# A fused perceiver layer: scale columns, roundings and one softmax moved off VectorE, with new orders and banks

### What does this kernel compute?

```python
x = x + xattn(layernorm(x), ctx, mask, ...)   # 16 heads of 16, 257 keys, masked; gate = sigmoid(rmsnorm(x) @ wg.T)
x = x + attn(layernorm(x), w_qkv, w_proj, q_gain)   # 16 heads, 4 kv heads, rope, causal, 32 positions
x = x + ffn(layernorm(x), w1, w2, w3)

def act_quant(x):
    scale = 127.0 / clip(max(abs(x), -1), 1e-5)
    return clip(round(x * scale), -128, 127) / scale
def ffn(x, w1, w2, w3):                       # hidden width 704
    h = silu(act_quant(x) @ wq(w1).T) * (act_quant(x) @ wq(w3).T)
    return act_quant(h) @ wq(w2).T
```

### What was edited?

In all tiles three 128x1 columns (zs, kap, osc) are computed by GpSimd instead of VectorE. For the last tiles, ScalarE takes two roundings (xi, hb), the masked keys (kbd) and a masked half of the attention output (oe), and in step 16 GpSimd does the subtraction and the scaling of the self-attention softmax. The mask row at the start goes from GpSimd to VectorE. The five lists of steps and some banks are new; the first score step stands ahead of two key projections, the GATE step of tile 15 stands just behind the last cross-attention products, and 5 extra matmuls run ahead of a wait (OWN) where the step has first waited for its bank. There are 252 extra matmuls by SPARE and OWN, 245 before by SPARE.

```diff
+LATE = TILES
 BANK = {
-    ... "B_wo": (1,), ... "FS0": (2,), "TT2": (3,), "TT3": (6,), "FS1": (0,), "FS2": (1,),
-    "S1": (5, 3, 2, 4), "S2": (2, 5, 1, 0), "K00": (2,), "K01": (5,),
+    ... "B_wo": (5,), ... "FS0": (6,), "TT2": (0,), "TT3": (2,), "FS1": (6,), "FS2": (6,),
+    "S1": (5, 3, 4, 2), "S2": (5, 2, 1, 0), "K00": (5,), "K01": (1,),
 SCHEDULE = { "pe": { "first": [
-            (0, "K", 0, 0), (0, "K", 0, 1), (0, "S", 0), (0, "V", 1), ...
+            (0, "S", 0), (0, "K", 0, 0), (0, "K", 0, 1), (0, "V", 1), ...
 ...
-            (15, "C_y"), (15, "D_pj"), (15, "PV", 2), (15, "PV", 3), (16, "D_QT"), (16, "B_O"), (16, "D_kT"),
-            (15, "GATE"), (16, "D_S"), (16, "C_xT"), (16, "B_oT"), (16, "C_z", 0), (16, "B_wo"), ...
+            (15, "C_y"), (15, "D_pj"), (15, "PV", 2), (15, "PV", 3), (15, "GATE"), (16, "B_O"), (16, "D_kT"),
+            (16, "D_QT"), (16, "D_S"), (16, "C_xT"), (16, "B_oT"), (16, "C_z", 0), (16, "B_wo"), ...
 SPARE = {
-    (16, "B_xT", 0): 18, (16, "B_qkv", 0): 8, (16, "D_PV", 0): 10, (16, "D_yT", 0): 3, (16, "C_hT", 0): 15,
-    (16, "C_y", 0): 4, (17, "D_kT", 0): 1, (17, "D_S", 0): 4, (17, "C_xT", 0): 32, (17, "C_z", 0): 5,
-    (17, "C_z", 2): 9, (17, "D_PV", 0): 9, (17, "D_yT", 0): 3, (17, "C_hT", 0): 19, (17, "C_y", 0): 10,
-    (18, "C_xT", 0): 37, (18, "C_z", 0): 5, (18, "C_hT", 0): 51, (18, "C_y", 0): 2,
+    (16, "D_S", 0): 4, (16, "C_z", 2): 3, (16, "B_xT", 0): 8, (16, "B_qkv", 0): 11, (16, "D_PV", 0): 25,
+    (16, "D_yT", 0): 3, (16, "D_pj", 0): 7, (17, "D_S", 0): 5, (17, "C_xT", 0): 30, (17, "C_z", 0): 5,
+    (17, "C_z", 2): 9, (17, "D_yT", 0): 8, (17, "C_hT", 0): 24, (17, "C_y", 0): 10, (18, "C_xT", 0): 37,
+    (18, "C_z", 0): 5, (18, "C_hT", 0): 49, (18, "C_y", 0): 4,
 }
+OWN = { (16, "B_O"): 5 }
 # GpSimd
-            pool.wait_ge(L_mask, 16)
-            g.tensor_scalar(mrow[:, :], mask8[:, :], 1.0, -NEG, ALU.subtract, ALU.mult).then_inc(W_mb, 1)
+                    elif k == "D_ks":
+                        g.tensor_scalar(zs[:, :], amc[:, :], rs2[:, :], fk[:, 0:1], ALU.mult, ALU.mult).then_inc(C_po, 1)
+                        g.tensor_scalar(kap[:, :], zs[:, :], zs[:, :], fk[:, 3:4], ALU.mult, ALU.mult).then_inc(C_po, 1)
+                    elif k == "C_osc":
+                        g.tensor_scalar(osc[:, :], hmc[:, :], fk[:, 2:3], 1.0, ALU.mult, ALU.mult).then_inc(C_os, 1)
+                    elif k == "D_s3":
+                        g.tensor_tensor(sc2, sc2, mx2[:, :].unsqueeze(2).to_broadcast([P, BT * KV, S]),
+                                        ALU.subtract).then_inc(B_s3, 1)
+                    elif k == "D_p3":
+                        g.tensor_tensor(pr2, pr2, rd2[:, :].unsqueeze(2).to_broadcast([P, BT * KV, S]),
+                                        ALU.mult).then_inc(B_p3, 1)
 # ScalarE
+                    elif k == "B_comb":
+                        sc.activation(fl(oe), ops[:, :, 0:S], ACT.Copy, scale=tab[:, C_EVEN:C_EVEN + 1]).then_inc(B_oe, 1)
+                    elif k == "D_kT":
+                        for j in range(2):
+                            last = sc.activation(kbd[:, :, j, :], xb("D_kT")[:, 0:P].rearrange("p (b k) -> p b k", b=BT), ACT.Copy,
+                                                 scale=mj[:, j:j + 1])
+                        last.then_inc(B_kbd, 1)
+                    elif k == "D_xi":
+                        sc.activation(xi[:, :], xf[:, :], ACT.Copy, bias=MAGIC, scale=qsc[:, :]).then_inc(C_st, 1)
+                    elif k == "C_hb":
+                        to = FH if i == END else FF
+                        sc.activation(hb[:, 0:to], hb[:, 0:to], ACT.Copy, bias=MAGIC, scale=hsc[:, :]).then_inc(C_q, 1)
+                        if i == END:
+                            sc.activation(hb[:, FH:FF], hb[:, FH:FF], ACT.Copy, bias=MAGIC, scale=hsc[:, :]).then_inc(E_h, 1)
 # VectorE
+            v.tensor_scalar(mrow[:, :], mask8[:, :], 1.0, -NEG, ALU.subtract, ALU.mult).then_inc(W_mb, 1)
-                    nxt(v.tensor_scalar(xi[:, :], xf[:, :], qsc[:, :], MAGIC, ALU.mult, ALU.add), 7)
+                    if i + 2 < LATE:
+                        nxt(v.tensor_scalar(xi[:, :], xf[:, :], qsc[:, :], MAGIC, ALU.mult, ALU.add), 7)
-                            v.tensor_scalar(hb[:, 0:to], hb[:, 0:to], hsc[:, :], MAGIC, ALU.mult, ALU.add).then_inc(C_q, 1)
+                            if i < LATE:
+                                v.tensor_scalar(hb[:, 0:FF], hb[:, 0:FF], hsc[:, :], MAGIC, ALU.mult, ALU.add).then_inc(C_q, 1)
 # TensorE
                     elif k == "B_O":
                         pe.wait_ge(was_read, n_read)
+                        for n in range(OWN.get((i, k), 0)):
+                            mm(xb(k)[:, 0:D], identb[:, :], w13T[0][:, 0, 0:D], start=True, stop=True)
                         pe.wait_ge(B_oT, i)
```

More of the change, by code:

```diff
@@ L116 @@
[L116 to L120, removed]
@@ new lines @@
+            (2, "V", 4), (3, "D_kT"), (3, "S", 0), (2, "PV", 1), (2, "PV", 2), (2, "PV", 3), (3, "B_st"),
+            (3, "C_xT"), (3, "D_QT"), (3, "V", 1), (3, "D_S"), (3, "S", 1), (3, "C_z", 0), (3, "B_O"),
+            (3, "K", 1, 0), (3, "B_oT"), (3, "K", 1, 1), (3, "B_wo"), (3, "PT", 0, 0), (3, "PT", 0, 1), (3, "S", 2),
+            (3, "V", 2), (3, "C_z", 1), (3, "B_xT"), (3, "PT", 1, 0), (3, "GATE"), (3, "PT", 1, 1), (3, "B_qkv"),
+            (3, "C_z", 2), (3, "Q_h"), (3, "S", 3), (3, "PV", 0), (3, "PV", 1), (3, "D_PV"), (3, "V", 3),
@@ new lines @@
+            (11, "C_z", 0), (11, "B_O"), (11, "K", 1, 0), (11, "B_oT"), (11, "K", 1, 1), (11, "B_wo"),
+            (11, "PT", 0, 0), (11, "PT", 0, 1), (11, "S", 2), (11, "V", 2), (11, "B_xT"), (11, "PT", 1, 0),
+            (11, "C_z", 1), (11, "PT", 1, 1), (11, "GATE"), (11, "B_qkv"), (11, "Q_h"), (11, "C_z", 2), (11, "S", 3),
+            (11, "PV", 0), (11, "PV", 1), (11, "D_PV"), (11, "PT", 2, 0), (11, "V", 3), (11, "K", 2, 0),
+            (11, "D_yT"), (11, "C_hT"), (11, "PT", 2, 1), (11, "Q_q"), (11, "C_y"), (11, "D_pj"), (11, "K", 2, 1),
@@ new lines @@
+            (12, "PT", 0, 0), (12, "PT", 0, 1), (12, "S", 2), (12, "V", 2), (12, "GATE"), (12, "B_xT"),
+            (12, "C_z", 1), (12, "PT", 1, 0), (12, "PT", 1, 1), (12, "C_z", 2), (12, "B_qkv"), (12, "Q_h"),
+            (12, "S", 3), (12, "PV", 0), (12, "PV", 1), (12, "D_PV"), (12, "V", 3), (12, "K", 2, 0), (12, "D_yT"),
+            (12, "C_hT"), (12, "PT", 2, 0), (12, "PT", 2, 1), (12, "Q_q"), (12, "C_y"), (12, "D_pj"),
+            (12, "K", 2, 1), (12, "V", 4), (12, "PT", 3, 0), (12, "PT", 3, 1), (13, "S", 0), (12, "PV", 2),
@@ new lines @@
+            (12, "PV", 3), (13, "B_st"), (13, "C_xT"), (13, "D_QT"), (13, "D_kT"), (13, "V", 1), (13, "D_S"),
+            (13, "S", 1), (13, "C_z", 0), (13, "B_O"), (13, "K", 1, 0), (13, "B_oT"), (13, "K", 1, 1), (13, "B_wo"),
+            (13, "PT", 0, 0), (13, "PT", 0, 1), (13, "S", 2), (13, "V", 2), (13, "B_xT"), (13, "C_z", 1),
+            (13, "PT", 1, 0), (13, "PT", 1, 1), (13, "GATE"), (13, "B_qkv"), (13, "Q_h"), (13, "C_z", 2),
+            (13, "S", 3), (13, "PV", 0), (13, "PV", 1), (13, "D_PV"), (13, "PT", 2, 0), (13, "V", 3),
@@ new lines @@
+            (13, "K", 2, 0), (13, "Q_q"), (13, "D_yT"), (13, "C_hT"), (13, "PT", 2, 1), (13, "K", 2, 1),
+            (14, "D_kT"), (13, "C_y"), (13, "D_pj"), (13, "V", 4), (14, "S", 0), (13, "PT", 3, 0), (14, "D_QT"),
+            (13, "PT", 3, 1), (14, "B_st"), (13, "PV", 2), (14, "D_S"), (13, "PV", 3), (14, "S", 1), (14, "V", 1),
+            (14, "B_O"), (14, "K", 1, 0), (14, "B_oT"), (14, "K", 1, 1), (14, "B_wo"), (14, "C_xT"),
+            (14, "PT", 0, 0), (14, "PT", 0, 1), (14, "S", 2), (14, "C_z", 0), (14, "V", 2), (14, "B_xT"),
@@ L178 @@
+            (18, "C_z", 1), (18, "C_z", 2), (18, "C_hT"), (18, "C_y"),
         ],
@@ new lines @@
+            (4, "EXP", 3, 3), (4, "K", 2, 1), (4, "PT", 3, 0), (4, "PT", 3, 1), (5, "CT", 3), (4, "V", 4),
+            (5, "EXP", 0, 0), (5, "CT", 4), (5, "D_QT"), (5, "EXP", 0, 1), (5, "C_xT"), (5, "EXP", 0, 2),
+            (5, "V", 1), (5, "EXP", 0, 3), (5, "C_z", 0), (5, "EXP", 1, 0), (5, "EXP", 1, 1), (5, "B_oT"),
+            (5, "K", 1, 0), (5, "K", 1, 1), (5, "D_S"), (5, "PT", 0, 0), (5, "PT", 0, 1), (5, "CT", 5),
+            (5, "EXP", 1, 2), (5, "EXP", 1, 3), (5, "EXP", 2, 0), (5, "B_xT"), (5, "C_z", 1), (5, "EXP", 2, 1),
@@ new lines @@
+            (6, "EXP", 3, 1), (6, "D_yT"), (6, "C_hT"), (6, "K", 2, 0), (6, "EXP", 3, 2), (6, "PT", 2, 0),
+            (6, "Q_q"), (6, "EXP", 3, 3), (7, "CT", 3), (6, "K", 2, 1), (6, "B_keep"), (6, "V", 4), (6, "PT", 3, 0),
+            (6, "PT", 3, 1), (7, "EXP", 0, 0), (7, "EXP", 0, 1), (7, "D_QT"), (7, "C_xT"), (7, "EXP", 0, 2),
+            (7, "EXP", 0, 3), (7, "V", 1), (7, "CT", 4), (7, "EXP", 1, 0), (7, "C_z", 0), (7, "B_oT"),
+            (7, "EXP", 1, 1), (7, "K", 1, 0), (7, "K", 1, 1), (7, "EXP", 1, 2), (7, "PT", 0, 0), (7, "PT", 0, 1),
@@ new lines @@
```

(148 more changed lines are left out.)

632 lines of the change are left out of this document (317 added, 315 removed), and 126 rows, old and new, of tables (BANK, SCHEDULE).

### What does the profiler show before the change?

How to read it: one execution, slowest core, us unless ns; L and a number is a source line. 1 busy time by engine, 2 the same in 40 slices (tenths; PEclk the granted TensorE clock), 3 DMA queues, 4 the chain that set the end, 5 groups by cost and what they waited for, 6 DMA issues and landing times. The chain is left out here.

```text
span 531.2 us, 20547 instructions
## 1 busy us (share of the span) xinstructions
PE 514.5 (97%) x7212; PEld 424.5 (80%) x7212; DVE 427.4 (80%) x1411; ACT 413.2 (78%) x1148; POOL 294.8 (55%) x519
## 2 busy tenths in 40 slices
PE   7899999999999999999999998999999999997997
PEld 6687887888887888788888877888887888776776
DVE  2487676897979798889979795888978986988975
ACT  4798988888889888888888895888888888682321
POOL 4525846666483847475674835575573838262410
PEclk9999999999999999999999998999999999998999
DMA  8553334132222324142332324142331221101000
GB/s 245 194 156 119 101 83 105 43 101 73 76 81 72 104 49 126 38 103 58 97 79 79 77 72 104 33 104 62 94 81 51 77 62 53 44 8 29 23 11 11
DMA packets 42804, 42.20 MB, mean 79 GB/s; under 512 B 16080, under 2 KB 33488, under 8 KB 42704
## 3 DMA queue, kind: packets, MB, share of 16 engines
q1 hardware_dynamic: 42704, 40.90, 28.4%
HBM read 38.13 MB, written 2.75 MB: 77 GB/s over the span
## 5 line engine op out<-in xcount | busy, mean ns | idle before, releaser
L1079 ACT ACTIVATE pr<-sm,nb 128x257 f32<-128x257 f32 x256 | 129.1, 508 | 7.5 <-DVE nb L1324 7.3
L1324 DVE CUSTOM_DVE_ANT_0 sm<-x_ps,mbias 128x257 f32<-128x257 f32 x256 | 102.0, 418 | 14.2 <-PE x_ps L1669 12.7
L850 POOL TENSOR_TENSOR cTl<-cx,cTh 128x512 fp32r<-128x512 f32 x64 | 81.5, 1291 | 14.9 <-ACT cTh L968 14.7
L1679 PE MATMUL x_ps<-tab,pr 128*128 128x128 f32 x512 | 71.0, 275 | 1.7 <-ACT pr L1079 1.5
L968 ACT ACTIVATE pt<-x_ps 128x512 f32<-128x512 f32 x112 | 64.6, 596 | 2.0 <-PE x_ps L1679 2.0
L856 POOL TENSOR_SCALAR rv<-mv 128x1 f32<-128x1 f32 x32 | 6.6, 206 | 107.4 <-DVE mv L1185 93.7
L1679 PEld LDWEIGHTS x_ps<-tab,pr 128*128 128x128 f32 x512 | 57.3, 141 | 5.9 <-ACT pr L1079 2.5
L858 POOL TENSOR_TENSOR sr<-sv,halfneg 128x20 f32<-128x20 f32 x16 | 57.3, 3583 | 1.3
L1549 PE MATMUL x_ps<-wvTh,cTh 128*128 128x256 f32 x256 | 57.6, 306 | 0.0
L1549 PE MATMUL x_ps<-wvTl,cTh 128*128 128x256 f32 x256 | 51.3, 282 | 0.0
L1549 PE MATMUL x_ps<-wvTh,cTl 128*128 128x256 f32 x256 | 51.3, 282 | 0.0
(11 more groups left out here) (210 smaller groups left out, 1291.4 us busy)
## 6 DMA issues: line engine op xcount, KB each, us to landing
...
```

Of the source, the lines that this page charges most:

```text
L850: g.tensor_tensor(cT[1][:, :, b % BT, :], cx[:, b % BT, :, :], cT[0][:, :, b % BT, :].bitcast(F32), ALU.subtract).then_inc(A_ctl, 1)
L1079: sc.activation(pr[:, b % 2, gr, :], sm[:, b % 2, gr, :], ACT.Exp, bias=nb[:, n:n + 1], scale=-1.0, accum_out=st[:, 0, b, gr:gr + 1]).then ...
L1324: v.tensor_tensor_reduce(out=sm[:, b % 2, gr, :], in0=xb(f"S{b}", gr)[:, 0:LK], in1=mbias[:, b, :], scale=1.0, scalar=0.1 * NEG, op0=ALU.a ...
L1679: last = tr(xb(f"PT{b}{c}")[:, gr * P:(gr + 1) * P], pr[:, b % 2, gr, c * P:(c + 1) * P], ident)
```

### What were the times without the change?

| | |
|---|---|
| time, three runs | 530.54 us median (528.8 to 530.58) |
| the profiled execution | 533.01 us, span 531.2 us |
| granted TensorE clock, mean | 0.994 |
| TensorE busy (matmul) | 514.5 us, 97% |
| VectorE busy | 427.4 us, 80% |
| ScalarE busy | 413.2 us, 78% |
| GpSimd busy | 294.8 us, 55% |

### Did it help?

Faster: a run takes 0.75% less time than it did.

| | before | after |
|---|---|---|
| median of ten runs | 529.42 us | 525.26 us |
| profiled execution | 533.01 us, span 531.2 us | 527.18 us, span 525.4 us |
| TensorE busy | 514.5 us, 97% | 508.4 us, 97% |
| VectorE / GpSimd busy | 427.4 / 294.8 us | 421.4 / 314.6 us |

The ratio is 0.9925, with a 95% interval of 0.9902 to 0.9948: 0.75% faster.

What follows compares the result with a forecast made beforehand. TensorE was taken to bound the second to last tile, and extra matmuls the drain where chains get shorter. 530.5 us less 2.6 (drain) and 1.6 (start) gave 526.3 us, between 521.5 and 530.3.

Steps and rivals of the forecast that it cites:

- The middle: Second tile to last: TensorE, busy 49.5 of 50 us, sets the time; three columns leaving VectorE are worth nothing.
- The gap at the start of step 16: Drain: closing a 2.13 us wait and 1.7 us of lowered clock, with some smaller waits, gains 3.5 us.
- The drain as a whole: Last tiles: 3.5 us gained less 0.9 us of added extra matmuls, which become the bound: 2.6 us.
- The start: Kernel start: mask row leaves GpSimd, saving 0.8 us of TensorE's wait; earlier first scores save 0.8 us: 1.6 us.
- The way to the other side: Step 16: slower GpSimd softmax, hand-overs and extras reopen a gap ahead of step 17, clock lost, 533 us; slower chance 0.08.

### Why the prediction's time was right and its sum was not

- **The total.** Forecast was a gain of 4.2 us, to 526.3; the ten runs went from 529.42 to 525.26 us, also 4.2 (ratio 0.9925, interval 0.9902 to 0.9948). Direction and size are right, but that they agree so closely is luck. The forecast put the whole gain into the start and the drain and none between them, and this step failed. In the two profiled executions, whose spans are 5.8 us apart, the start gave 0.8 us, which can't be told from its spread (1.6 forecast), the drain 2.0 (2.6 forecast), and the tiles between them 3.0: from the matmuls that sum the softmax statistics of tile 3 to those of tile 15 it was 347.59 us before and 344.55 after.

- **The middle, main cause.** The prediction read "TensorE busy 49.5 of 50 us" as "nothing can be won between the second and the last tile, so three small columns that leave VectorE are worth nothing there". Yet five tiles in which TensorE hardly stood still took 145.66 us before and 143.51 after, 0.43 us a tile, and the stretch from tile 13 to tile 15 went from 52.55 to 50.78 us; the other tiles gave 0.9 us back. With the three columns put back on VectorE in the changed kernel it took 528.14 us (ratio to the kernel before 0.9975, interval 0.9954 to 0.9997): of a gain of 0.75%, 0.25% is left. In its trace the five tiles are 0.9 us longer than in the changed kernel (half of it in tile 5), the stretch from tile 13 to 15 is 1.1 longer, the drain 0.6. But the columns alone, moved to GpSimd in the kernel before, gave 530.13 us (1.0019, 0.9988 to 1.0050): nothing. So the main cause of the measured outcome is the VectorE time that the columns free, together with lists of steps and banks that are laid out for it: two thirds of the gain need the columns, and the columns bring them only with the new lists. The lists have a share of their own: with the columns back the five tiles took 144.39 us, so 1.3 of their 2.2 us stay.

  Which list or bank it is stays open. With TensorE's old order of steps put back in tiles 5 to 11, the changed kernel took 529.54 us (0.9997, 0.9965 to 1.0029), the whole gain lost. But two tiles then took 58.67 us, more than the 58.24 of the kernel before (57.46 in the changed one), while the last tile and the drain kept their gain: a part of that loss is a misfit of old order and new lists. No run had the new order on the old lists, and a misfit can be in the loss with the columns put back as well.

  Where the room was is read from the trace, and no run took one wait away by itself: over two tiles the matmuls show hardly a hole (busy 58.22 of 58.24 us), but the weight loads ahead of them waited, 6.1 us by the listed waits before and 4.2 after. With the columns put back it was 4.7, and with the columns alone 5.7, in the order of the times (57.46, 57.68, 58.21 and 58.24 us for 4.2, 4.7, 5.7 and 6.1). The kernel with TensorE's old order breaks that order (5.7 at 58.67 us), so these waits aren't the whole account.

  The Trainium skill (Perfetto Trace Analysis, "Identifying the Most-Contended Engine") says that the busy share of matmuls doesn't tell how near TensorE is to its limit, and that the busy share of weight loads is one of the measures to use instead. This trace agrees: from 100 to 150 us the matmul's share is 99% before and after, and that of the weight loads goes from 82% to 84%.

- **The gap at the start of step 16.** Forecast: closing a 2.13 us wait and the stretch at 0.66 of the clock behind it is, with some smaller waits, worth about 3.5 us. Mis-sized: the kernel before with that gap filled and nothing else changed kept its clock at 1.00, but only 1.1 us went from the stretch between the last statistics matmul and the end (55.7 to 54.6 us), and the time didn't move measurably (529.83 us, 0.9992, 0.9960 to 1.0025: 2.1 us at most). Of the wait, 1.2 us came back one step later, for the masked keys of VectorE: TensorE wasn't what bounded that step, so its lost clock was partly time that it would have waited anyway.

- **The drain as a whole.** Forecast: 2.6 us, little of it from the moved work. About right: the stretch behind the last statistics matmul shrank by 2.0 us (55.7 to 53.7). But the moved work has its half: with all ten moved operations of the drain back on VectorE, orders kept, the stretch was 54.7 us, so the moves bring 1.0 us of it. The forecast also had the extra matmuls as the bound of what follows: from the maximum of the second-last tile's hidden rows to the end it was 22.0 us before and 22.4 after, though VectorE is busy for 10.5 us of it instead of 12.8. Five more extra matmuls stand there (0.6 us at 0.122 us each), which goes with it, but no run took extra matmuls away.

- **The start.** Forecast: 1.6 us. Not shown: in the profiled execution the softmax statistics of tile 1 came 3.6 us later (41.01 to 44.63 us) and those of tile 3 0.8 us sooner (127.95 to 127.13), while two other kernels with the same new start had the latter at 127.31 and 128.51 us. The mask row moved its wait rather than removing it: TensorE waited 0.96 us for the low part of a block before and 1.02 us for the low part of a weight now, since the mask row takes VectorE 1.38 us just ahead of it. And the new list of ScalarE has a copy ahead of ready exponentials, and its context block landed only after ScalarE had stood there for 3.99 us; TensorE stood for 3.66 us (1.50 before), and was granted 0.50 of its clock from 25 to 30 us. With that one step put back the wait vanished; the time of 524.88 us (0.9903, 0.9871 to 0.9936) can't be told from the changed kernel's. The forecast looked at what moved between engines and not at what the new lists put first.

- **The way to the other side.** Forecast as a risk: two 128x512 operations on GpSimd at 1.51 us each, a gap, and 533 us. It didn't come: they took 1.05 us each there, 0.19 us of the gap was left, and from 486 us to the end TensorE's listed waits are 0.3 us.
